# The modulation rows of a fused adaLN block: their products, their weights and the broadcast condition in other places

## The diff under test

The two products of the modulation rows move from behind gate_front(1) to the place in front of gate_front(0), and from bank 2 to bank 7. As bank 7 is also an output of gate_front(0), the first product of that function that writes it now waits for VectorE's copy of the rows, and that copy moves in front of VectorE's first low part of `x_in`. Their weights (`mid`, 384 KB, which also holds attn_w and next_w) are issued behind the second 256 KB piece of Wz instead of behind the fourth, so the second half of the tokens (`own`), W2 and the last two pieces of Wz come behind them. The condition is broadcast by ScalarE, right behind the SiLU that makes it, instead of by GpSimd behind its four Wz blocks.

```diff
--- before.py
+++ after.py
@@ -280,11 +280,11 @@
             load_piece("wz", 0)
             sp.wait_ge(s_lead_in, 16)
             load_piece("wz", 1)
+            sp.dma_start(packed["mid"][:], mid_d).then_inc(s_packed_in["mid"], 16)
             sp.dma_start(lead[:, COLS + LEAD_TILES * D:], own_d).then_inc(s_own_in, 16)
             load_weight("w2")
             for k in range(2, J):
                 load_piece("wz", k)
-            sp.dma_start(packed["mid"][:], mid_d).then_inc(s_packed_in["mid"], 16)
             for k in range(2):
                 load_piece("wh", k)
             sp.dma_start(bo_rows, rows_d.broadcast_to([P, D])).then_inc(s_rows_in, 16)
@@ -322,10 +322,6 @@
                 pool.wait_ge(s_s_hi[j], p + 1)
                 nc.gpsimd.tensor_tensor(s_lo[:, j, at], s32[:, j, at], s_hi[:, j, at], ALU.subtract
                                         ).then_inc(s_s_lo[p][j], 1)
-
-            def broadcast(out, column, made):
-
-                nc.gpsimd.tensor_scalar(out[:], ones[:], column, 1.0, ALU.mult, ALU.mult).then_inc(made, 1)
 
             nc.gpsimd.memset(minus_half[:], -0.5).then_inc(s_half, 1)
             nc.gpsimd.memset(one_column[:], 1.0).then_inc(s_half, 1)
@@ -339,9 +335,6 @@
             rsqrt(1, 0, X_SETS[0])
             rsqrt(1, 1, X_SETS[1])
             split_hi("wz", range(J))
-            pool.wait_ge(s_ones, 1)
-            pool.wait_ge(s_silu_c, 1)
-            broadcast(silu_wide, silu_c[:], s_wide)
             rsqrt(1, 2, X_SETS[2])
             rsqrt(1, 3, X_SETS[3])
             own_low()
@@ -473,6 +466,9 @@
             load_table(ACT.Silu)
             act.wait_ge(s_lead_in, 16)
             nc.scalar.activation(silu_c[:], cols[:, C_COND:C_COND + 1], ACT.Silu).then_inc(s_silu_c, 1)
+            act.wait_ge(s_ones, 1)
+            act.wait_ge(s_silu_c, 1)
+            nc.scalar.activation(silu_wide[:], ones[:], ACT.Copy, scale=silu_c[:]).then_inc(s_wide, 1)
             act.wait_ge(s_mod1_psum, 1)
             nc.scalar.activation(shift1[:], bank[7][:, 0:1], ACT.Copy).then_inc(s_mod1, 1)
             act.wait_ge(s_half, 2)
@@ -769,6 +765,8 @@
             turned1_low(0)
             turned1_low(1)
             split_lo("wz", blocks=range(1))
+            dve.wait_ge(s_rows_psum, 1)
+            nc.vector.tensor_copy(mod_rows[:], bank[7][:, 0:3 * D + 1]).then_inc(s_rows, 1)
             front_low(0)
             split_lo("wz", blocks=range(1, 2))
             front_low(1)
@@ -781,8 +779,6 @@
             split_lo("wz", blocks=range(3, J))
             front_low(3)
             normalised1(3)
-            dve.wait_ge(s_rows_psum, 1)
-            nc.vector.tensor_copy(mod_rows[:], bank[2][:, 0:3 * D + 1]).then_inc(s_rows, 1)
             dve.wait_ge(s_lb_psum, 1)
             nc.vector.tensor_scalar(ab_column[:], bank[1][:, P:P + 1], cols[:, C_AB:C_AB + 1], None, ALU.add
                                     ).then_inc(s_ab, 1)
@@ -952,6 +948,8 @@
                     if made is not None:
                         pe.wait_ge(made, i + 1)
                     for j in range(J):
+                        if (i, j) == (0, J - 1) and made is None:
+                            pe.wait_ge(s_rows, 1)
                         nc.tensor.matmul(bank[4 + j][:], w["wz"][:, i, plane(j)], xin_hi[:, i, 0:N],
                                          start=i == 0 and w is w_hi, stop=False)
                 pe.wait_ge(s_xin_lo, i + 1)
@@ -1159,9 +1157,8 @@
             def modulation_rows():
                 pe.wait_ge(s_wide, 1)
                 pe.wait_ge(s_packed_in["mid"], 16)
-                pe.wait_ge(s_xin, 3)
-                nc.tensor.matmul(bank[2][:, 0:3 * D], silu_wide[:], wmod2[:, 0:3 * D], start=True, stop=True)
-                nc.tensor.matmul(bank[2][:, 3 * D:3 * D + 1], wmod2[:, 3 * D:], silu_c[:], start=True, stop=True
+                nc.tensor.matmul(bank[7][:, 0:3 * D], silu_wide[:], wmod2[:, 0:3 * D], start=True, stop=True)
+                nc.tensor.matmul(bank[7][:, 3 * D:3 * D + 1], wmod2[:, 3 * D:], silu_c[:], start=True, stop=True
                                  ).then_inc(s_rows_psum, 1)
 
             def shift_through_attention():
@@ -1180,9 +1177,10 @@
             keep_busy(bank[6], 1)
             front_planes_high(1)
             front_planes_low()
+            modulation_rows()
             gate_front(0)
             gate_front(1)
-            modulation_rows()
+            pe.wait_ge(s_xin, 2)
             shift_through_attention()
             gate_front(2)
             pe.wait_ge(s_xin, J)
```

## The program it belongs to

```python
mod = (silu(c) @ wmod).reshape(B, 6, 1, -1)
sa, ca, ga, sb, cb, gb = (mod[:, k] for k in range(6))
ga, gb = (sign(g) * maximum(abs(g), 0.25) for g in (ga, gb))       # sign(0) = 1
h = layernorm(x) * (1 + ca) + sa
# minGRU: four large products and a scan
x_in, x_skip = silu(h @ W1 + b1), silu(h @ W2 + b2)                # 128 -> 512
z, h_tilde = sigmoid(x_in @ Wz + bz), x_in @ Wh + bh               # 512 -> 512
s = scan over the sequence: s = (1 - z) * s + z * h_tilde
x = x + ga * ((x_skip + s) @ Wo + bo)                              # 512 -> 128
h = layernorm(x) * (1 + cb) + sb
# feed-forward part: layer norm, attn_w, one expert per block of 256 tokens, next_w, two GELUs
x = x + gb * ffn(h)
```

## The kernel as it stood

| | before |
|---|---|
| time, median of 3 runs | 80.28 us (80.14 to 83.24) |
| the profiled execution: its time, its span on the slowest core | 80.64 us, 79.0 us |
| spans of the 8 cores | 77.7 to 79.0 us |
| TensorE busy | 72.9 us (92%) |
| VectorE, ScalarE, GpSimd busy | 54.8, 47.7, 20.7 us |
| TensorE's share of the chain that ended last | 84% |
| TensorE's waits for other engines that the trace lists | 1.5 us for the normalised tiles (VectorE), 1.1 us for its own sequencer, 0.4 us for the condition, 0.3 us for the first plane of x_in (ScalarE) |
| loads | 5.06 MB read from HBM |

### Profiler output for the unedited kernel

One profiled execution on the slowest core, in us unless ns is written; L12 is line 12 of the kernel. 1 busy time (PEld: TensorE's weight loads), 2 busy tenths in 40 slices (PEclk: granted clock), 3 DMA queues, 4 the chain that ended last, 5 costly groups with the idle time before them and its releaser, 6 DMA issues.

```text
span 79.0 us, 2011 instructions; the slowest of 8 cores (77.7 to 79.0 us)
## 1 busy us (share of the span) xinstructions
PE 72.9 (92%) x599; PEld 50.3 (64%) x599; DVE 54.8 (69%) x155; ACT 47.7 (60%) x107; POOL 20.7 (26%) x36
## 2 busy tenths in 40 slices
PE   4974898999999999999999999999999999999960
PEld 1341443346454444454468988899999999978940
DVE  0038852999959986009999995876999999863330
ACT  3312567994530899999964244576093716967940
POOL 5007424834100000993000005063032440550000
PEclk9999999999999999999999999999999999999999
DMA  0855989996796000000000000000000000000012
GB/s 0 213 197 169 207 300 282 270 231 20 92 359 229 6 0 4 0 0 0 0 8 0 0 0 0 0 0 8 4 0 8 0 4 0 0 8 0 4 66 66
DMA packets 3034, 5.45 MB, mean 69 GB/s; under 512 B 336, under 2 KB 976, under 8 KB 3024
## 3 DMA queue, kind: packets, MB, share of 16 engines
q1 hardware_dynamic: 2880, 5.26, 25.9%
q10 hardware_dynamic: 144, 0.07, 0.3%
HBM read 5.06 MB, written 0.26 MB: 67 GB/s over the span
## 4 chain that ended last, share of the span: by engine, by line
PE 84%; DMA 5%; DVE 4%; issue 1%; POOL 1%; ACT 1%; DVEq 0%; ACTq 0%; POOLq 0%
PE bank L893 16%; PE bank L890 16%; PE bank L889 16%; PE bank L955 9%; DMA lead_sb<-lead 5%; PE bank L1123 5%; PE bank L959 4%; PE bank L1015 2%; PE bank L1055 1%; PE bank L1105 1%; PE bank L1096 1%; DVE n L596 1%; PE bank L912 1%; PE bank L1088 1%; PE bank L1035 1%
## 5 line engine op out<-in xcount | busy, mean ns | idle before, releaser
L893 PE MATMUL bank<-xin_lo,wh_hi 128*128 128x128 f16 (+2 forms) x64 | 16.1, 272 | 0.0
L890 PE MATMUL bank<-xin_hi,wh_lo 128*128 128x128 f16 (+2 forms) x64 | 16.1, 272 | 0.0
L889 PE MATMUL bank<-xin_hi,wh_hi 128*128 128x128 f16 (+2 forms) x64 | 16.1, 272 | 0.0
L619 DVE SCALAR_TENSOR_TENSOR bb<-bank,bh,z 128x128 f32<-128x128 f32 (+2 forms) x16 | 7.5, 471 | 6.3 <-ACT z L421 4.4
L421 ACT ACTIVATE z<-bank,lead_sb 128x128 f32<-128x128 f32 (+2 forms) x16 | 7.6, 475 | 6.7 <-PE bank L893 6.6
L311 POOL TENSOR_TENSOR rstd<-var_eps,minus_half 128x2 f32<-128x2 f32 (+1 forms) x10 | 7.0, 704 | 16.1 <-DVE var_eps L575 16.1
L893 PE MATMUL bank<-xin_lo,wz_hi 128*128 128x128 f16 (+1 forms) x48 | 9.9, 237 | 0.0
L890 PE MATMUL bank<-xin_hi,wz_lo 128*128 128x128 f16 (+1 forms) x48 | 9.9, 237 | 0.0
L889 PE MATMUL bank<-xin_hi,wz_hi 128*128 128x128 f16 (+1 forms) x48 | 9.9, 237 | 0.0
L323 POOL TENSOR_TENSOR s_lo<-wh_raw,s_hi 128x256 f16<-128x256 f32 (+1 forms) x7 | 4.4, 634 | 17.7 <-ACT s_hi L434 17.7
L317 POOL TENSOR_TENSOR xin_lo<-hs,xin_hi 128x512 f16<-128x512 f32 x4 | 4.5, 1163 | 11.7 <-ACT xin_hi L407 11.7
(11 more groups left out here) (142 smaller groups left out, 169.4 us busy)
## 6 DMA issues: line engine op xcount, KB each, us to landing
wz_raw<-wz SPq DMA_DIRECT2D x4, 256.0 KB, 6.1
wh_raw<-wh SPq DMA_DIRECT2D x2, 512.0 KB, 10.2
w_raw<-w SPq DMA_DIRECT2D x2, 256.0 KB, 5.9
up_raw<-up SPq DMA_DIRECT2D x2, 256.0 KB, 13.5
dn_raw<-dn SPq DMA_DIRECT2D x2, 256.0 KB, 14.3
mid_sb<-mid SPq DMA_DIRECT2D x1, 384.0 KB, 7.5
lead_sb<-lead SPq DMA_DIRECT2D x1, 272.0 KB, 3.9
lead_sb<-own SPq DMA_DIRECT2D x1, 256.0 KB, 5.2
```

The source lines that it names most:

```text
L619: nc.vector.scalar_tensor_tensor(out=bb[:, j, at], in0=hidden_bank(grp, j), scalar=bh64[:, j:j + 1], in1=z[:, j, at], op0=ALU.add, op1=ALU ...
L889: nc.tensor.matmul(psum, w_hi[n][:, block, w_cols], v_hi, start=first, stop=False)
L890: nc.tensor.matmul(psum, w_lo[n][:, block, w_cols], v_hi, start=False, stop=False)
L893: return nc.tensor.matmul(psum, w_hi[n][:, block, w_cols], v_lo, start=False, stop=final)
```

## Timing with the edit

New time over old: 1.008, so slower.

| | before | after |
|---|---|---|
| time, median of 9 runs | 80.33 us | 81.14 us |
| ratio of the runs, 95% interval | | 1.008 [1.0045, 1.0115] |
| the profiled execution: its time, its span on the slowest core | 80.64 us, 79.0 us | 80.86 us, 79.2 us |

By the ratio the kernel became slower by about 0.6 us, where 0.2 us of gain had been forecast. Each set of nine runs holds two slow ones (82.07 and 83.24 us before, 82.23 and 82.25 us after), which the ratio leaves out.

The account below looks back on a forecast made before the run. TensorE's program order was taken to bound the kernel from 13.11 us on; work behind gate_front(1) comes 0.44 us earlier, the bank 7 wait takes back 0.25 us, leaving about 0.2 us: 80.05 us, 79.5 to 80.7 us in 8 of 10 cases.

Parts of the forecast that it names:

- The hole in front of Wz's first product: TensorE, about 12.67 to 13.11 us: about 0.44 us free while the first Wz product waits for ScalarE's first plane.
- the price of the rows: TensorE, 18.34 to 19.13 us: the rows' products cost 0.79 us there, which the change takes out of the full stretch.
- The wait for VectorE's copy out of bank 7: Fourth Wz product: wants bank 7 at 14.1 us, free only at about 14.35 us, so 0.25 us is lost.
- The weights in time: Loads in the front: mid lands at about 11.3 us, so the weights should be there for the moved rows' products.
- The copy pushes VectorE's low parts by up to 0.55 us; their products have that much slack: VectorE in the front: the copy partly fills 1.39 us of idle time; the push on low parts was claimed harmless.
- The way to a slower kernel that was named: Front: mid lands only at about 13.4 us, rows hold up gate_front(0) by 1.1 us; with the copy about 80.8 us.

## Looking back

### Why the prediction was wrong

The forecast was a gain of about 0.2 us; the kernel became 0.6 us slower. The main cause is not where the change acts: taking GpSimd's two waits and its broadcast out of GpSimd's program made a small operation near the end of the kernel, in the chain of the last layer norm, start 0.35 us late. The stretch from the first product of the core's own planes to the end became 0.42 us longer by it. With this part of the change alone the kernel took 1.005 [1.001, 1.0089] of the time of before, and the stretch was 0.41 us longer; with three instructions put back into GpSimd's program in the changed kernel, all but 0.03 us of it was gone. That kernel was still no faster than before, at 1.0039 [1.0005, 1.0073], for a second loss stands in the front: VectorE's copy of the rows makes tiles late that TensorE transposes, which cost 0.15 to 0.57 us, by core, against 0.23 us gained there. Times below are counted from the start of the last front products, the second half of front_planes_low.

Point by point:

- **The hole in front of Wz's first product and the price of the rows: right in the mechanism, and close in the sum partly by luck.** Of the 0.2 us forecast as the net gain, 0.23 us came up to the transposes of the own tiles, which started 9.85 us behind the last front products instead of 10.08 us (10.13 and 10.14 us on two cores). Two sizes were off and nearly cancelled. The wait for VectorE's copy out of bank 7 took 0.31 us where 0.25 us was forecast (the first four Wz products took 1.33 us instead of 1.02 us). The place that the rows left gave back 0.08 us more than the 0.79 us of the forecast: the small product that had stood behind them is now followed by the next one after 0.14 us instead of 0.22 us.
- **The weights in time: right.** The prediction had them landed at about 11.3 us. On the slowest core they were issued at 4.99 us and landed 6.1 us later, and on all cores the rows' products followed the front products without a wait.
- **"The copy pushes VectorE's low parts by up to 0.55 us; their products have that much slack": wrong by what stood behind them.** The low parts did have slack: no product waited for them. But the same program, further down, makes the normalised tiles that TensorE transposes next, and these had less slack than the push. TensorE wants the last two in its third and fourth transpose, and VectorE started them 9.5 to 9.9 us behind the last front products, before 8.7 to 9.4 us. The transposes lost 0.15 to 0.57 us, by core. Where GpSimd's work on the third and fourth Wz piece made two of VectorE's low parts take 1.1 us instead of 0.68 us, on five of eight cores, the loss was 0.56 to 0.57 us; elsewhere, with one such clash, 0.15 to 0.24 us. The clashes alone do not cost this: before the change three cores had two of them as well, and their transposes ran through. The copy in front of them is what used up the slack. With VectorE's normalising moved ahead of two low parts, the transposes ran through on all cores and the stretch up to the first product of the own planes took 12.88 us, against 13.10 to 13.17 us before the change and 13.03 to 13.45 us after it. The Trainium skill, page "SBUF — State Buffer", section "SBUF: two separate sides", says that a GpSimd operation that reads SBUF and a VectorE operation with two SBUF inputs exclude each other for the whole instruction. The trace agrees in that both are longer where they meet, VectorE's 1.10 us instead of 0.68 us and GpSimd's 0.97 us instead of 0.62 us.
- **GpSimd's broadcast leaves its program: no cost was given to it, and this was the larger loss.** The prediction has no term for GpSimd's program; it let only TensorE's own order count, as TensorE had no listed wait from 13.11 us on. In the last layer norm a one-tile power on GpSimd (the variance to the power -0.5) stands between VectorE's variance and VectorE's next step. It started 0.15 us after its input before, 0.50 us after, on each of 8 cores, and TensorE's last large products came 0.39 us late (slowest core of each kernel). The stretch from the first product of the own planes to the end grew from 54.06 to 54.48 us (means of 8 cores). What matters is the number of instructions ahead of that power, three more or three fewer: the two waits and a memset put back gave 0.15 us and 54.09 us; three waits that were long satisfied, at another place and with no operation, gave 0.15 us and 54.12 us; the kernel before with the broadcast moved to ScalarE alone gave 0.48 us and 54.47 us.
- **The way to a slower kernel that was named**, weights that land too late, did not happen in the changed kernel. With three instructions put back into GpSimd's program, and the same loads, it did happen in a small way on one core of eight: there the weights landed at 12.34 us, and the rows' products started 0.10 us later behind the front products than on the others.

The sum by core: 0.23 us gained, 0.15 to 0.57 us lost at the transposes, 0.42 us lost at the end, so 0.3 to 0.8 us slower, against 0.6 us (0.36 to 0.92 us) measured. With both losses mended and the moved loads, rows, copy and broadcast left in place the kernel took 0.9966 [0.9934, 0.9999] of the time of before, a gain of 0.3 us, with an interval from almost 0 to 0.5 us.

What is shown is that the delay follows the count of instructions, that it lies between GpSimd's own wait for the input, which ends 0.05 us behind the input in both kernels, and the power (0.09 us before, 0.44 to 0.45 us after), and that a read of 8 KB on an instruction queue moves with it (on time: it comes at about 62 to 64 us, ahead of the power; late: at 67 to 68 us, 0.6 to 0.9 us behind the power's start). That the power waits at a break between two blocks of GpSimd's instructions is inferred from these; no record of the trace names such a wait, and the read is not what the power waits for, as it comes after its start. The Trainium skill, page "Runtime: NRT & Kernel Launch", section "Instruction fetch mechanics", says that each engine's instructions are refilled in blocks and that the cost of crossing a block boundary is mostly hidden. If the read marks such a crossing, the trace of the kernel before agrees: around the read GpSimd's low part starts 0.89 to 0.90 us behind the power ahead of it, no later than in the changed kernel (0.89 to 0.97 us), where no read falls there. At the late power it was 0.35 us in the open, though GpSimd had been idle for 3.5 us.

### What to carry to other kernels

When an operation is put into an engine's program, follow that engine to the next result that the bottleneck waits for, not only to the results right behind the insertion; and see which other engine's work falls on it there. When instructions are taken out of an engine that has critical small operations late in the kernel, compare their start with the end of their input in both traces: if it starts later after the same input on an idle engine, count the instructions ahead of it; here three more took the delay away. A change of half a per cent can be decided by that alone (0.42 us of 80 us here), so compare stretches of all cores, front and rest apart, before the reason is sought where the change was made.

### What the runs showed of the hardware that was not expected

- Three instructions fewer in GpSimd's program made an operation more than 50 us later start 0.33 to 0.35 us later after its input, on all 8 cores, in each of the three kernels that lacked them; three waits that wait for nothing undo it.
- A wait inside a group of matmuls can be missing from the list of TensorE's waits. The four transposes as one row of the timeline went from 0.60 to 1.08 us, and the list has no entry for them: only 0.14 us of the 0.48 us by which it grew are shown as idle.
